# Laying attention probabilities out by key block, so that their product with the values takes wide matmuls

### Which function is being tuned?

```python
I = jnp.einsum('bth,bhts->bts', iw, logits)
I = jnp.where(causal, I, NEG)
vals, idx = jax.lax.top_k(I, TOPK)
...
scores = jnp.einsum('bthd,btkd->bhtk', q, k_sel) * hd ** (-0.5)
scores = jnp.where(valid[:, None], scores, NEG)
p = jax.nn.softmax(scores, axis=-1)
o = jnp.einsum('bhtk,btkd->bthd', p, v_sel)
return o.reshape(B, S, H * hd) @ wo
```

### Which lines change?

Within a head the ten blocks of the probabilities are ordered by key block instead of by query block: key block 0 with query blocks 0 to 3 first, then key block 1 with query blocks 1 to 3, and so on. The product with the values then takes one matmul of 512, 384, 256 or 128 columns for each key block and pass, 12 in place of 30, all accumulating in the same bank. The source `probs` keeps its order, so the writes of the high and low parts go to places apart: query blocks 2 and 3 take two instructions each, on ScalarE and on VectorE, where they took one. The transposing DMA is unchanged.

```diff
+        KOFF = (0, 4, 7, 9)
+
+        def by_keys(half, t):
+
+            blocks = half.rearrange("p (n s) -> p n s", n=10)
+            source = probs[:, span(t)].rearrange("p (n s) -> p n s", n=t + 1)
+            if t == 0:
+                return [(blocks[:, 0:1], source)]
+            pieces = [(blocks[:, t:t + 4:3], source[:, 0:2])]
+            if t >= 2:
+                pieces.append((blocks[:, t + 5:2 * t + 4], source[:, 2:]))
+            return pieces
...
                     for i, t in enumerate(ROWS):
                         act.wait_ge(s["recs_ok"], 4 * gs + i + 1)
-                        act.activation(pws[u][HI][:, span(t)], probs[:, span(t)], ACT.Identity,
-                                       scale=erecs[:, t:t + 1]).then_inc(s["ph_hi"], 1)
+                        for to, of in by_keys(pws[u][HI], t):
+                            ins = act.activation(to, of, ACT.Identity, scale=erecs[:, t:t + 1])
+                        ins.then_inc(s["ph_hi"], 1)
...
                     for i, t in enumerate(ROWS):
                         dve.wait_ge(s["ph_hi"], 4 * gs + i + 1)
-                        dve.scalar_tensor_tensor(out=pws[u][LO][:, span(t)], in0=probs[:, span(t)],
-                                                 scalar=erecs[:, t:t + 1], in1=pws[u][HI][:, span(t)],
-                                                 op0=ALU.mult, op1=ALU.subtract).then_inc(s["ph_lo"], 1)
+                        for (to, of), (high, _) in zip(by_keys(pws[u][LO], t), by_keys(pws[u][HI], t)):
+                            ins = dve.scalar_tensor_tensor(out=to, in0=of, scalar=erecs[:, t:t + 1], in1=high,
+                                                           op0=ALU.mult, op1=ALU.subtract)
+                        ins.then_inc(s["ph_lo"], 1)
...
                     W(pe, s["o_lo"], g)
-                    for t in range(TT):
-                        n = 0
-                        for k in range(t + 1):
-                            for a, c in PASSES:
-                                o = OFF[t] + k * P
-                                ins = pe.matmul(OB[:, tok(t)], vv[:, bs % 2, a, k, :], pT[:, c, o:o + P],
-                                                start=(n == 0), stop=(n == 3 * t + 2))
-                                n += 1
+                    for k in range(TT):
+                        for i, (a, c) in enumerate(PASSES):
+                            o = KOFF[k] * P
+                            ins = pe.matmul(OB[:, k * P:TT * P], vv[:, bs % 2, a, k, :], pT[:, c, o:o + (TT - k) * P],
+                                            start=(k == 0 and i == 0), stop=(k == TT - 1 and i == 2))
                     ins.then_inc(s["pv_mm"], 4)
```

More of the change, by code:

```diff
@@ L626, in p_hi @@
                         act.wait_ge(s["recs_ok"], 4 * g + i + 1)
-                        act.activation(pw[:, HI, span(t)], probs[:, span(t)], ACT.Identity,
-                                       scale=erecs[:, t:t + 1]).then_inc(s["ph_hi"], 1)
+                        for to, of in by_keys(pw[:, HI], t):
+                            ins = act.activation(to, of, ACT.Identity, scale=erecs[:, t:t + 1])
+                        ins.then_inc(s["ph_hi"], 1)
                 def o_hi(h, g):
@@ L902, in p_lo @@
                         dve.wait_ge(s["ph_hi"], 4 * g + i + 1)
-                        dve.scalar_tensor_tensor(out=pw[:, LO, span(t)], in0=probs[:, span(t)],
-                                                 scalar=erecs[:, t:t + 1], in1=pw[:, HI, span(t)],
-                                                 op0=ALU.mult, op1=ALU.subtract).then_inc(s["ph_lo"], 1)
+                        for (to, of), (high, _) in zip(by_keys(pw[:, LO], t), by_keys(pw[:, HI], t)):
+                            ins = dve.scalar_tensor_tensor(out=to, in0=of, scalar=erecs[:, t:t + 1], in1=high,
+                                                           op0=ALU.mult, op1=ALU.subtract)
+                        ins.then_inc(s["ph_lo"], 1)
                 def o_lo(h, g):
```

### What does the profiler show before the change?

The page is one execution under the profiler, slowest core; times in us unless marked ns, Lnnn a source line. Parts: engine busy times, 40 slices in busy tenths (PEclk is TensorE's granted clock), DMA queues, the critical chain, the costliest instruction groups (busy, mean ns, idle before and its releaser), DMA issues. The chain is left out here.

```text
span 1826.3 us, 40055 instructions
## 1 busy us (share of the span) xinstructions
PE 1770.0 (97%) x13200; PEld 1087.4 (60%) x13200; DVE 1381.5 (76%) x2986; ACT 993.9 (54%) x2012; POOL 366.5 (20%) x610
## 2 busy tenths in 40 slices
PE   7997999999999999999999999999999999999998
PEld 3444555555565555646645444888888887884443
DVE  5788887868778787788857454777777777777986
ACT  5545766246671576618844334666666666663332
POOL 0000000000000000001100771332323233224660
PEclk9998999999999999999999999999999999999999
DMA  9941433133331333326628885788888888867983
GB/s 366 396 155 29 105 59 70 46 81 71 60 57 50 85 59 69 72 75 116 110 82 191 299 279 180 267 295 300 292 293 287 301 291 294 297 214 258 306 273 129
DMA packets 277259, 331.34 MB, mean 181 GB/s; under 512 B 194216, under 2 KB 195752, under 8 KB 270000
## 3 DMA queue, kind: packets, MB, share of 16 engines
q1 hardware_dynamic: 253104, 189.66, 36.8%
q0 software_dynamic: 24064, 140.52, 21.6%
HBM read 216.87 MB, written 67.13 MB: 155 GB/s over the span
## 5 line engine op out<-in xcount | busy, mean ns | idle before, releaser
L475 POOL TENSOR_SCALAR erec<-erec 128x1 f32<-128x1 f32 x256 | 48.7, 190 | 857.3 <-DVE erec L922 855.9
L1866 DVE SCALAR_TENSOR_TENSOR wp<-raw,wp 128x2816 f16<-128x2816 f32 (+1 forms) x90 | 199.7, 2219 | 19.8 <-ACT wp L1669 19.8
L645 ACT ACTIVATE probs<-probs,nmx 128x512 f32<-128x512 f32 (+3 forms) x256 | 141.0, 551 | 81.2 <-DVE nmx L938 81.2
L2136 PE MATMUL fb<-tiles,wp 128*128 128x256 f16 (+1 forms) x1728 | 169.6, 255 | 0.0
L1669 ACT ACTIVATE wp<-raw 128x2816 f16<-128x2816 f32 (+1 forms) x90 | 165.5, 1839 | 3.4 <-DMA raw<-in_w13s 3.2
L2152 PE MATMUL fb<-wp,rhp 128*128 128x512 f16 (+3 forms) x864 | 163.9, 343 | 0.0
L2136 PEld LDWEIGHTS fb<-tiles,wp 128*128 128x128 f16 x1728 | 144.7, 98 | 16.0
L1871 DVE SCALAR_TENSOR_TENSOR wp<-raw,wp 128x1536 f16<-128x1536 f32 (+1 forms) x92 | 114.5, 1245 | 48.6 <-ACT wp L1674 48.4
L1726 ACT ACTIVATE rhp<-rhf 128x256 f16<-128x256 f32 (+1 forms) x144 | 54.8, 381 | 174.9 <-DVE rhf L1942 174.9
L857 DVE SCALAR_TENSOR_TENSOR small<-rl,iw,small 128x128 f32<-128x128 f32 x240 | 124.6, 545 | 14.7 <-ACT rl L588 14.7
L1041 PE MATMUL pair<-kiT,qiT 128*128 128x128 f16 (+3 forms) x624 | 108.2, 300 | 19.3 <-DVE qiT L963 9.8
(11 more groups left out here) (318 smaller groups left out, 3580.7 us busy)
## 6 DMA issues: line engine op xcount, KB each, us to landing
raw<-in_w13s SPq DMA_DIRECT2D x42, 512.0 KB, 5.4
sorted_scratch<-zrow SPq DMA_DIRECT2D x20, 1024.0 KB, 13.3
tiles<-sorted_scratch SPq DMA_DIRECT2D x32, 512.0 KB, 4.8
expert_scratch<-later SPq DMA_DIRECT2D x32, 512.0 KB, 3.7
raw<-in_w2s SPq DMA_DIRECT2D x44, 256.0 KB, 3.3
xt<-in_x SPq DMA_DIRECT2D x20, 256.0 KB, 4.1
oT<-in_wqi SPq DMA_DIRECT2D x4, 1024.0 KB, 7.8
wo<-in_wmod SPq DMA_DIRECT2D x4, 1024.0 KB, 10.6
```

The source lines that it names most:

```text
L645: act.activation(probs[:, span(t)], probs[:, span(t)], ACT.Exp, scale=-1.0, bias=nmx[:, t:t + 1], accum_out=esum[:, t:t + 1]).then_inc(s[" ...
L1866: dve.scalar_tensor_tensor(out=wp13[:, slot, LO, 0:width], in0=raw13[:, slot, 0:width], scalar=SW, in1=wp13[:, slot, HI, 0:width], op0=ALU ...
L2136: ins = pe.matmul(HB[u][ct][0:m, g, 0:w], wp13[:, u, a, a0:a0 + m], xT[:, u, c * KT + k, 0:w], start=(n == 0), stop=(n == 11))
```

### What were the times without the change?

| what | value |
|---|---|
| median of 3 runs | 1828.57 us |
| the profiled execution | 1828.09 us, its span 1826.3 us |
| PE (TensorE matmul) busy | 1770.0 us, 97% |
| PEld (weight load, overlaps PE) busy | 1087.4 us, 60% |
| DVE (VectorE) busy | 1381.5 us, 76% |
| ACT (ScalarE) busy | 993.9 us, 54% |
| POOL (GpSimd) busy | 366.5 us, 20% |
| mean granted TensorE clock, share of full speed | 0.993 |
| 200 us from 800 (mostly the last batch's attention) | PE 192.61, DVE 150.69, ACT 120.92 us busy |

### What was expected?

TensorE and VectorE were taken to bound the last batch almost equally, VectorE passing TensorE after the change. 1828.6 us plus 4.7 for the last batch plus 2 for the earlier ones gave about 1835 us, range 1828 to 1842.

### What happened to the run time?

Slower: a run takes 0.84% more time than it did.

The kernel takes 1844.01 us (median of 6 runs, 1841.47 to 1845.79) against 1828.08 us before (6 runs): slower by 0.84%, ratio 1.0084 with a 95% interval of 1.0073 to 1.0094. The profiled execution took 1841.47 us, its span 1839.7 us, 13.4 us more than before.

The account below looks back on a forecast made before the run.

Parts of the forecast that it names:

- The estimates: Attention loops: fixed cost of one more instruction per head, 0.2 us on ScalarE and 0.13 us on VectorE.
- what was expected: TensorE's product of probabilities and values: 18 of 30 matmuls dropped, same 3840 columns, 0.05 us shorter per head.
- The forecast's way to the other side: Attention heads: extra pieces overlap neighbours, cost under 0.1 us a head, 0.05 us kept: about 1826 us; faster given 0.05.
- The step that failed first: First three batches: VectorE's 0.94 us wait hides most; heads with extra work may lose 0.1 to 0.3 us; 2 us in all.
- The second step that failed: Last batch: VectorE's period 5.80 to 6.26 us; 14 heads times 0.46, less 1.7 us of lead: plus 4.7 us.

### Why the prediction got the mechanism and missed the size

The forecast was 1835 us with a range of 1828 to 1842; the kernel takes 1844.01 us, above the range.

**The main cause.** Each head gets two more instructions on ScalarE and two more on VectorE, because the probabilities of query blocks 2 and 3 are no longer written in one piece. With those four split writes alone, in the old layout and with the old 30 matmuls, the kernel took 1844.13 us, ratio 1.0083, the whole of the change's 1.0084. With the 12 wide matmuls alone it took 1827.96 us, ratio 0.9997. Split on ScalarE alone it took 1838.28 us, on VectorE alone 1835.13 us. The traces agree: at a transpose right after the attention of the last batch, both the change and the split writes alone are 15.35 us later than before, and the wide matmuls alone 0.41 us.

**What an instruction costs.** The estimates were 0.2 us for a further piece on ScalarE and 0.13 us on VectorE. Six pieces on VectorE take 2.20 us where four took 1.94 for the same 1280 elements: 0.13 us each. Six on ScalarE take 2.27 us where four took 1.90: 0.185 us each. Both estimates held. The Trainium skill's page "VectorE: DVE Perf Modes", in its section on the TRN2 errata, says that VectorE and ScalarE instructions that read SBUF run longer than specified by a fixed cost per instruction, and not by a constant factor. The trace agrees in so far as the same 1280 elements take longer in six pieces than in four.

**TensorE gained what was expected, and it was worth nothing.** The product was to get 0.05 us shorter per head. From the start of the product to the start of the next matmuls it took 1.68 us in the last batch before:

```profile
895.20 1.84 PE L1203 MATMUL OB<-small,vv 128*128 128x128 f16 x30
896.88 0.81 PE L1041 MATMUL mid<-kT,qiT 128*128 128x512 f16 x3
```

and 1.63 us after:

```profile
921.36 1.79 PE L1218 MATMUL OB<-small,vv 128*128 128x512 f16 x12 [0.83 <-DVE oT L925]
922.99 1.46 PE L1299 MATMUL pair<-wo,oT 128*128 128x512 f16 x6
```

The columns are the same 3840, so only the fixed part of 18 matmuls goes. The Trainium skill's page "TensorE: Matmul & The Clock Gate", section "Back-to-back issue gap", gives N/2.4 + 2.5 ns for one matmul on its own; for 18 fewer that makes an estimate of 0.045 us, and the trace agrees with 0.05. The same section says that in a stream with weight loads the formula is too low at 128 columns, 56 ns where 81 were measured; here the 30 matmuls took 1.68 us, 56 ns each, so in this kernel the formula holds. The forecast's way to the other side, 1826 us if the 0.05 us per head were kept, was also too large by its own terms: kept in the 16 heads of the last batch, where alone it was not given up, it makes 0.8 us.

**The step that failed first: the earlier batches.** They were put at 2 us in all, with 0.1 to 0.3 us in each head that also carries layer-norm or weight-splitting work. They lost 8.5 us, of which 7.7 us in the heads. In a head without such work VectorE's wait of 0.94 us did hide the cost, as forecast. In a head with it there was little wait or none left, and the 0.44 us by which the split lengthens VectorE's chain (about 0.18 us of later start and 0.26 us of longer work) went through to TensorE, in whole or in part. A head of the second batch with layer-norm statistics, before:

```profile
398.48 1.94 DVE L903 SCALAR_TENSOR_TENSOR xr<-probs,erec,xr 128x512 f16<-128x512 f32 x4
...
402.81 0.66 DVE L916 SCALAR_TENSOR_TENSOR qT<-PJ,qT 128x512 f16<-128x512 f32 x1
...
403.52 0.33 PEld L1041 LDWEIGHTS mid<-kT,qT 128*128 128x128 f16 x3 [0.59 <-DVE qT L916]
```

and after:

```profile
403.47 2.20 DVE L919 SCALAR_TENSOR_TENSOR xr<-probs,erec,xr 128x256 f16<-128x256 f32 x6
...
408.06 0.66 DVE L932 SCALAR_TENSOR_TENSOR qT<-PJ,qT 128x512 f16<-128x512 f32 x1
...
408.77 0.33 PEld L1058 LDWEIGHTS mid<-kT,qT 128*128 128x128 f16 x3 [1.13 <-DVE qT L932]
```

VectorE stands without idle time ahead of the query's low part in both, so TensorE was already waiting 0.59 us for it before, and waits 1.13 us after. At ScalarE's first high part of this head the kernel after is 4.83 us behind (402.07 against 397.24), at that of the next head 5.26 us (413.43 against 408.17): 0.43 us lost in one head. In the first batch the ten heads with extra work, the third to the twelfth, lost 0.36 to 0.45 us each; in the second and in the third, two lost about 0.43 and three more about 0.25. In two of the ten, the seventh and the ninth, it was ScalarE that had no idle time, as it splits weights there for 1.90 us just ahead of the query: the split on ScalarE alone lost 0.37 us in each, and that on VectorE alone nothing. The three batches lost 4.5, 1.5 and 2.5 us, of which 0.85 us in the third is something else (last section). The wait to look for was there in the trace of before: heads whose query row on VectorE had little or no idle time ahead of it, most of them with TensorE waiting behind it.

**The second step that failed: a lead in the last batch.** The period there was forecast at 6.26 us in place of 5.80 and is 6.25, by 0.18 us of later start and 0.26 us of longer work. From 14 heads times 0.46 us the forecast took off 1.7 us, since TensorE came every 5.89 us, and VectorE, at 5.80, was thought to be running ahead of need (these 0.09 us make 1.3 us over 14 heads, so the 1.7 does not come out of them). That lead was worth nothing. Before the change TensorE did go without a wait through most of the batch, but at its end it waited for VectorE, 2.5 us in all:

```profile
906.36 1.83 PE L1203 MATMUL OB<-small,vv 128*128 128x128 f16 x30 [0.50 <-DVE oT L909]
...
911.53 1.83 PE L1203 MATMUL OB<-pT,vv 128*128 128x128 f16 x30 [2.04 <-DVE oT L909]
```

and it still is, for longer, after it:

```profile
926.98 1.79 PE L1218 MATMUL OB<-pT,vv 128*128 128x512 f16 x12 [2.53 <-DVE oT L925]
```

So VectorE set the end of this batch before the change too, and nothing was taken off: at the query's high parts the delay grew by about 0.4 us a head from the first head on, and the batch lost 6.8 us in place of 4.7, about fifteen times 0.45. One head lost 1.13 us, when ScalarE waited 0.57 us for a transposing DMA. The kernel before had such a wait too, later in the batch, where the delay shrank by 0.36 us, so the two about cancel:

```profile
902.22 1.92 ACT L689 ACTIVATE xr<-probs,erec 128x512 f16<-128x512 f32 x4 [0.69 <-DMA small<-xr]
```

Why these transposes came late was not tried.

### What carries over to other kernels?

Fewer and wider matmuls over the same columns save a few nanoseconds each (0.05 us for 18 here), while an extra small instruction on ScalarE or VectorE costs 0.13 to 0.19 us; a layout for TensorE that splits the writes of the other engines has to earn that back first. The busy share does not tell who has slack: TensorE was at 97% and VectorE at 76%, yet before the change TensorE already waited for VectorE in most heads with extra work and at the end of the last batch. Look at each kind of stage by itself, at its busiest iteration and at its last wait, before an addition is called hidden.

### What did the runs show of the hardware that was not expected?

In the two profiled executions the clock hid part of the loss. After the attention, in the same stretch of work, 3.5 us of before went at a mean granted clock of 0.55 of full speed, between the levels of 1.2 and 2.4 GHz and mostly at the lower one; TensorE had idled 1.64 us just ahead of it. Windows of before (busy time and instructions of each engine, granted clock, DMA):

```profile
979.00:982.50 3.50, 3.46 (x9) 1.28 (x10) 2.77 (x4) 2.29 (x4) 0.00 (x0) 0.55 1.03 286
```

After the change the same idle time of 1.64 us came, and the clock stayed at full speed:

```profile
994.07:997.57 3.50, 3.46 (x17) 1.60 (x18) 2.77 (x4) 2.29 (x4) 0.00 (x0) 1.00 0.97 270
```

17 matmuls were done where 9 were, and the delay fell from 15.07 to 13.38 us across it. Whether the clock falls there differs from trace to trace. With the split writes alone it fell twice after the attention (mean 0.62 over 4.44 us, 0.55 over 3.64 us), and the delay rose from 15.35 to 17.04 us; with the wide matmuls alone it stayed at full speed. One such stretch moves a span by about 1.7 us here, so the loss is better read from the delay ahead of it: 15.35 us, where the profiled spans differ by 13.4 and the medians by 15.9.

One short loop of TensorE, the output projection of the third batch (24 matmuls of 512 columns, three in each turn), took 6.25 us before, where a like run took 5.34. With the wide matmuls it took 7.05 us (791.81 to 798.86), with 0.21 us of idle time ahead of each of four turns that nothing in the trace explains ("issue"):

```profile
795.00 0.81 PE L1299 MATMUL OB<-wo,oT 128*128 x3 [0.21 <-issue]
796.02 0.81 PE L1299 MATMUL OB<-wo,oT 128*128 x3 [0.21 <-issue]
```

The kernel with the wide matmuls alone shows the same stalls (0.23 to 0.26 us), and the one with the split writes alone shows no such idle time, but took 6.61 us. Over this stretch the wide matmuls alone went from 0.62 us ahead of the kernel before (723.70 against 724.32 us at a query of the third batch) to 0.29 us behind it (814.16 against 813.87 at the first of the fourth). This loop is the 0.85 us that the third batch lost outside its heads. The cause was not tried and stays open.
